# Attention stage in new orders on four engines, with x normalised by ScalarE

**Profiler page.** How to read it: one execution, slowest core, us unless ns; L and a number is a source line. 1 busy time by engine, 2 the same in 40 slices (tenths; PEclk the granted TensorE clock), 3 DMA queues, 4 the chain that set the end, 5 groups by cost and what they waited for, 6 DMA issues and landing times. The chain is left out here.

```text
span 729.0 us, 13632 instructions
## 1 busy us (share of the span) xinstructions
PE 648.1 (89%) x3284; PEld 492.3 (68%) x3284; DVE 576.3 (79%) x1920; ACT 454.1 (62%) x1111; POOL 434.1 (60%) x389
## 2 busy tenths in 40 slices
PE   4678999999999899997839999999999999999991
PEld 2345666666666566674628888888888778777770
DVE  5659998888889888877736787877776579999994
ACT  3556677776767576773426676666666566666661
POOL 3524788777777778777641576767667543333331
PEclk9769999999999999999878999999999999999995
DMA  7701222221211600000012233133310032222221
GB/s 231 309 9 47 67 74 74 73 69 69 69 54 37 212 8 8 8 8 5 4 38 73 89 110 90 62 105 101 101 51 33 33 107 104 95 93 86 86 86 44
DMA packets 29865, 55.12 MB, mean 76 GB/s; under 512 B 6370, under 2 KB 13522, under 8 KB 29826
## 3 DMA queue, kind: packets, MB, share of 16 engines
q1 hardware_dynamic: 23170, 44.11, 18.6%
q0 software_dynamic: 6656, 10.57, 4.1%
HBM read 26.16 MB, written 31.78 MB: 79 GB/s over the span
## 5 line engine op out<-in xcount | busy, mean ns | idle before, releaser
L368 POOL DMA_INDIRECT slot_x<-a_wide,a_slot_now x128 | 133.9, 1046 | 61.2 <-issue 37.0
L1129 POOL DMA_INDIRECT routed_y<-y_rows,dest x80 | 91.7, 1146 | 22.5 <-issue 17.9
L356 POOL TENSOR_TENSOR a_rs<-a_ve,mhalf 128x4 f32<-128x4 f32 (+1 forms) x52 | 67.3, 1295 | 38.2 <-DVE a_ve L774 22.3
L1493 DVE TENSOR_TENSOR hid<-gated,bank 128x512 f32<-128x512 f32 (+1 forms) x96 | 57.2, 596 | 40.5 <-PE bank L1681 30.4
L1309 ACT ACTIVATE gated<-bank 128x512 f32<-128x512 f32 (+1 forms) x96 | 50.6, 527 | 59.9 <-PE bank L1681 58.2
L1679 PE MATMUL bank<-xf_hi,xf_lo 128*128 128x512 f32 (+1 forms) x192 | 71.2, 371 | 1.4 <-DVE xf_lo L1484 1.4
L1453 POOL TENSOR_TENSOR h_lo<-hid,h_hi 128x512 fp32r<-128x512 f32 x24 | 34.2, 1425 | 63.4 <-ACT h_hi L1362 63.4
L1426 POOL TENSOR_TENSOR h_lo<-hid,h_hi 128x512 fp32r<-128x512 f32 (+1 forms) x32 | 32.6, 1018 | 63.4 <-ACT h_hi L1316 60.2
L1680 PE MATMUL bank<-xf_lo,xf_hi 128*128 128x512 f32 (+1 forms) x192 | 69.0, 359 | 0.0
L1681 PE MATMUL bank<-xf_hi 128*128 128x512 f32 (+1 forms) x192 | 68.9, 359 | 0.0
L1369 ACT ACTIVATE gated<-bank 128x512 f32<-128x512 f32 x64 | 37.9, 592 | 38.2 <-PE bank L1748 38.0
(11 more groups left out here) (212 smaller groups left out, 1956.7 us busy)
## 6 DMA issues: line engine op xcount, KB each, us to landing
routed_y<-shared SPq DMA_DIRECT2D x16, 512.0 KB
routed<-routed_y SPq DMA_DIRECT2D x16, 512.0 KB, 3.5
slot_x<-a_wide SPq DMA_DIRECT2D x10, 524.0 KB, 6.6
xg<-slot_x SPq DMA_DIRECT2D x16, 262.0 KB, 2.7
res<-x SPq DMA_DIRECT2D x16, 256.0 KB, 3.0
out<-fin SPq DMA_DIRECT2D x16, 256.0 KB, 2.0
slot_x<-a_wide,a_slot_now POOLq DMA_INDIRECT x128
raw<-rg SPq DMA_DIRECT2D x8, 256.0 KB, 2.8
```

The source lines that it names most:

```text
L356: g.tensor_tensor(dst[:, 0:width], src[:, 0:width], mhalf[:, 0:width], ALU.pow).then_inc(S[done], 1)
L368: g.indirect_dma_start(out=slot_x, out_offset=bass.IndirectOffsetOnAxis(ap=slot_now[q][:, c:c + 1], axis=0), in_=row_of(xf[q], c % J), in_ ...
L1129: g.indirect_dma_start(out=routed_y, out_offset=bass.IndirectOffsetOnAxis(ap=dest[k][:, j:j + 1], axis=0), in_=y_rows[k % 2][:, j * H:(j + ...
L1493: v.tensor_tensor(hid[c % 2][:, 0:n], gated[c % 2][:, 0:n], up_ps[c % 2][:, 0:n], ALU.mult).then_inc(R["r_hid"], 1)
```

**Timings so far.**

| | before |
|---|---|
| median of 3 runs | 731.84 us (731.38 to 732.8) |
| profiled execution, its own time | 730.77 us |
| its span | 729.0 us |
| TensorE matmul busy | 648.1 us (89%) |
| VectorE busy | 576.3 us (79%) |
| ScalarE busy | 454.1 us (62%) |
| GpSimd busy | 434.1 us (60%) |

**Reference program.**

```
def ln(x): return (x - mean(x)) / sqrt(var(x) + 1e-5)
def attention(xn):                      # 16 heads of 8
    q, k, v = split(xn @ w_qkv.T + b_qkv)
    q, k = silu(q), softmax(k, over rows)
    o = q @ (k.T @ v)                   # per head
    o = ln(o) * ln_g + ln_b
    gate = sigmoid((xn @ w_g1.T + b_g1) @ w_g2.T + b_g2)
    return (o * gate) @ w_out.T + b_out
x = x + ln(attention(ln(x)))
f = ln(x)
logits = rms(f) @ router_w.T            # 8 experts, best 2 of each row
shared = (silu(f @ sg) * (f @ su)) @ sd # 128 -> 1024 -> 128
routed = sum over the 2 experts: w * ((silu(f @ rg) * (f @ ru)) @ rd)
                                        # each expert takes its first 1280 rows
x = x + ln(shared + routed)
```

**Patch.** Each engine's list of the first stage is written anew as a step of named jobs, with a lag in batches for each: `live(k)` is true where batch i-k exists, so the jobs of one step belong to batches i+2 to i-4. There are 22 steps in place of 18. ScalarE normalises x with a scale and a bias (VectorE computes the bias, minus mean times scale), where VectorE did it before. The normalised output is turned into `small_ps` in place of `turn_ps`, the ranks go to `turn_ps` in place of `kg_ps`. The output bias is added by one matmul over 33 partitions (its high part in row 0, its low part in row 32) in place of two over one. GpSimd computes the low part of every fourth chunk of the shared expert's hidden values, where it did every second; VectorE has the others. Waits that the lists' order implies are left out in the loop. The weights that only the setup reads lie in `raw` and `shared`.

```diff
-            s_raw = wide[:, 0:3 * IS]
+            s_raw = shared[:, 0:3 * IS]
+            POOL_LOWS = (3,)
             def steps(fori, step):
-                for i in range(4):
+                for i in range(-2, 4):
                     step(i // 2, i, i % 2)
-                with fori(2, B // 2 - 1) as h:
+                with fori(2, (B - 2) // 2) as h:
                     step(h, h * 2, 0)
                     step(h, h * 2 + 1, 1)
-                for i in range(B - 2, B + 2):
+                for i in range(B - 2, B + 4):
                     step(i // 2, i, i % 2)
-            def stages(i):
-
-
-                if not isinstance(i, int):
-                    return (True,) * 7
-                return i < B, 1 <= i <= B, i >= 2, i >= 2, i + 1 < B, i + 2 < B, i >= 3
+            def turns(h, i, q):
+                static = isinstance(i, int)
+                live = lambda lag: not static or 0 <= i - lag < B
+                live_x = lambda lag: not static or 0 <= i - lag < B + 4
+                first = lambda lag: static and i == lag
+                last_of = lambda lag: (q - lag) % 2 == 1
+                chunk = lambda lag, c: (h + (q - lag) // 2, (q - lag) % 2 * 4 + c)
+                return live, live_x, first, last_of, chunk
...
+                def normalise_x(b):
+                    ready(act, "nmr", b + 1)
+                    ready(act, "rs12", b + 1, B + 4)
+                    if isinstance(b, int):
+                        ready(act, "aT_ps", b)
+                        ready(act, "xnT_ps", b)
+                    for j in range(J):
+                        o = nc.scalar.activation(tile_of(xn, j), res[:, ds(b * N + j * H, H)], ACT.Identity,
+                                                 bias=nmr[:, j:j + 1], scale=rs[:, j:j + 1])
+                    o.then_inc(S["xn"], 1)
...
+                def affine_out(b):
+                    ready(act, "onT_ps", b + 1)
+                    if isinstance(b, int):
+                        ready(act, "u", b)
+                    nc.scalar.activation(oa, small_ps[:, :], ACT.Identity, bias=lnb[:, 0:1],
+                                         scale=lng[:, 0:1]).then_inc(S["oa"], 1)
...
+                def shift_of_x(b, q):
+                    ready(v, "rs12", b + 1, B + 4)
+                    if isinstance(b, int):
+                        ready(v, "mv1", b + 1)
+                        ready(v, "xn", b)
+                    means = mv[q][:, :].rearrange("p (j s) -> p j s", s=2)[:, :, 0]
+                    v.scalar_tensor_tensor(out=nmr[:, :], in0=means, scalar=-1.0, in1=rs[:, 0:J],
+                                           op0=ALU.mult, op1=ALU.mult).then_inc(S["nmr"], 1)
...
+                def turn_output(b, rows_done):
+                    ready(pe, "on", b + 1)
+                    if isinstance(b, int):
+                        ready(pe, "aT", b + 1)
+                        ready(pe, "ek", b + 1)
+                        ready(pe, "kvn", b + 1)
+                        ready(pe, "oa", b)
+                    ready(pe, "yr", rows_done, B // 2)
+                    transposes(small_ps, on).then_inc(S["onT_ps"], 1)
+                def projected(b):
+                    ready(pe, "u", b + 1)
+                    if isinstance(b, int):
+                        ready(pe, "on", b + 1)
+                        ready(pe, "res", b)
+                        ready(pe, "ssq_o", b + 1)
+                        ready(pe, "ssq_y", b)
+                    if isinstance(b, int) and b == 0:
+                        pe.wait_ge(S["setup_dve"], 10)
+                    mm(oy_ps[:, :], pick[:, :], bo_parts[:, :].rearrange("p (o h) -> p o h", o=1)
+                       .broadcast_to([LO + 1, J, H]), start=True, stop=False, skip_group_check=True)
+                    for j in range(J):
+                        o = mm(tile_of(oy_ps, j), u[:, j * P:(j + 1) * P], wo_c[:, :],
+                               start=False, stop=(j == J - 1), skip_group_check=True)
+                    o.then_inc(S["y_ps"], 1)
...
```

The new step of TensorE, and then those of VectorE, ScalarE and GpSimd:

```diff
+                    live, live_x, first, last_of, chunk = turns(h, i, q)
+                    if live(3):
+                        down(*chunk(3, 0))
+                    if live(2):
+                        gate(*chunk(2, 0))
+                        logits(i - 2)
+                        up(*chunk(2, 0))
+                    if live(-1):
                         turn_xn(i + 1)
+                    if first(-1):
+                        gate_weights()
+                    if live(4):
+                        if last_of(4):
+                            shared_rows(h + (q - 4) // 2, i)
+                    if live(2):
+                        logits_in_rows(i - 2)
+                    if live(0):
+                        attended(i)
+                    if live(-1):
+                        keys(i + 1)
+                    if live(2):
+                        gate(*chunk(2, 1))
+                        up(*chunk(2, 1))
+                    if live(3):
+                        down(*chunk(3, 1))
+                    if live(2):
+                        gate(*chunk(2, 2))
+                        ranks(i - 2)
+                    if live(-1):
+                        queries(i + 1)
+                    if live(0):
+                        turn_output(i, h + (q - 3) // 2)
+                    if live(3):
+                        down(*chunk(3, 2))
+                    if live(2):
+                        up(*chunk(2, 2))
+                    if live(3):
+                        down(*chunk(3, 3))
+                    if live(-1):
+                        turn_exp(i + 1)
+                    if live(0):
+                        projected(i)
+                    if live(1):
+                        turn_features(i - 1, (q - 1) % 2)
+                    if live(-1):
+                        weighted_x(i + 1)
+                        gating(i + 1)
+                        key_values(i + 1)
+                    if live(2):
+                        gate(*chunk(2, 3))
+                        up(*chunk(2, 3))
...
+                    live, live_x, first, last_of, chunk = turns(h, i, q)
+                    if live(2):
+                        squared_scale(i - 2)
+                    if live(0):
+                        one_over_sum(i)
+                    if live(2):
+                        features(i - 2, h + (q - 2) // 2, (q - 2) % 2)
+                    if live(3):
+                        low(*chunk(3, 0))
+                    if live(-1):
+                        shift_of_x(i + 1, (q + 1) % 2)
+                    if first(-1):
+                        gate_weights_in()
+                    if live(-2):
+                        stats_of_x(i + 2, h + (q + 2) // 2, (q + 2) % 2)
+                    if live(2):
+                        mean_square(i - 2)
+                    if live(3):
+                        hidden(*chunk(3, 2))
+                    if live(0):
+                        weighted_x_in(i)
+                    if live(-2):
+                        moments_of_x(i + 2, (q + 2) % 2)
+                    if live(2):
+                        features_low(i - 2)
+                    if live(1):
+                        variance_of_y(i - 1)
+                    if live(0):
+                        kv_scaled(i)
+                    if live(3):
+                        low(*chunk(3, 1))
+                        low(*chunk(3, 2))
+                        hidden(*chunk(3, 3))
+                    if live(0):
+                        kv_in_heads(i)
+                        kv_centred(i)
+                    if first(0):
                         output_weights()
+                    if live(3):
+                        logit_distance(i - 3)
+                    if live(4):
+                        weights_of(i - 4)
+                    if live(1):
+                        add_residual(i - 1)
+                    if live(2):
+                        hidden(*chunk(2, 0))
+                        logits_in(i - 2)
+                    if live(1):
+                        stats_of_res(i - 1)
+                    if live(2):
+                        top_of(i - 2)
+                    if live(1):
+                        moments_of_res(i - 1)
+                    if live(2):
+                        top_experts(i - 2)
+                    if live(-2):
+                        variance_of_x(i + 2, (q + 2) % 2)
+                    if live(0):
+                        variance_of_out(i)
+                    if live(2):
+                        experts_in_rows(i - 2, (q - 2) % 2)
+                    if live(-1):
+                        key_max(i + 1)
+                    if live(2):
+                        one_hot(i - 2, (q - 2) % 2)
+                    if live(1):
+                        variance_of_res(i - 1)
+                    if live(-1):
+                        key_bias(i + 1)
+                    if live(2):
+                        chosen_experts(i - 2)
```

(205 more changed lines are left out.)

985 lines of the change are left out of this document (423 added, 562 removed).

**After the run.** The edit saved 4.5% of the run time.

The changed kernel takes 696.92 us in the median (695.93 to 702.0, 4 runs), the kernel before 731.61 us (728.93 to 732.8, 4 runs): a ratio of 0.9545, with a 95% interval of 0.949 to 0.9599. The prediction was 717 us, with a range of 703 to 731. The time is 20 us under the forecast and outside the range.

What follows compares the result with a forecast made beforehand. The prediction took TensorE's in-order queue, held up by VectorE and ScalarE, to set the attention stage's pace. From 731.8 us, 17 us gained in the loop less 2 us lost draining gave 717 us, range 703 to 731.

Steps and rivals of the forecast that it cites:

- holds on TensorE's in-order list set the pace: Attention stage: no engine is full; VectorE and ScalarE hold up TensorE's in-order queue about 1.5 us a batch.
- the order was worth more than the work taken away: Attention stage: little work goes; new orders matter more, putting other matmuls between a TensorE product and its use.
- the ranks, out of the bank of the keys, let chains overlap: Attention stage: ranks no longer hold the keys' bank, so chains can overlap; no separate size given.
- the output's new bank: Attention stage: the output is turned into another bank, so chains can overlap; no separate size given.
- the turn falls from 20 to 18.8 us: Attention loop: the period of one batch falls from 20 to about 18.8 us, 17 us over about 14 full batches.
- a floor of 18.2 us: Attention loop: TensorE's busy 18.5 us a batch less 0.35 for a bias matmul, if every hold went.
- 0.6 us of holds: Attention loop: what the expected period of about 18.8 us leaves above TensorE's bound of 18.2 us.
- TensorE bounds the new turn: Attention loop: the new period is bounded by TensorE, at 18.2 us if every hold went.
- the way to a slower kernel that was named: Four re-interleaved queues meet in a cycle, VectorE late for TensorE each turn: half a microsecond a batch, 739 us; slower 0.15.
- a deeper pipeline costs 2 us at its ends: Attention stage's ends: the deeper pipeline needs two more turns to drain, estimated at 2 us lost.
- VectorE's work falls by 0.2 us a turn: Attention loop: VectorE loses normalising x (1.1 us), gains a remainder (0.68 us) and a tiny shift; net about -0.2 us.
- ScalarE's 15.4 us a turn: Attention loop: ScalarE rises from 14.2 to about 15.4 us a batch, with four normalising instructions of about 0.28 us.

**Why the prediction was right in its mechanism and wrong in its size.**

The main cause: in the new lists, with the ranks in another bank, TensorE no longer waits in the loop of the attention stage. It is busy for 162.30 of 162.30 us over nine turns, where it had 13.5 us of waits in 180 us before, and a turn fell from 20.42 to 17.90 us in the mean of twelve; these make 30.2 of the 34.9 us between the two profiled spans. The step of the prediction that failed is the size of this fall: 1.2 us a turn were forecast, 17 us in all, and 2 us were to be lost at the ends. The loop gave 13 us more than its 17, and the ends gained 4.7 us in place of losing 2.

- **That holds on TensorE's in-order list set the pace, and that the order was worth more than the work taken away: right.** All the moved work (x normalised by ScalarE, one bias matmul in place of two, and on GpSimd one remainder less, the low part of a chunk of the shared expert's hidden values) put into the old lists gave 730.1 us, nothing beyond the interval, although VectorE's busy time fell from 161.9 to 150.8 us in 180: the wait for the mask shrank from 9.5 to 0.3 us, and the other waits grew from 4.0 to 11.3. The new lists with the old work took 715.2 us. The parts do not add up to the whole: the moved work and the lists gained 1.0 and 15.9 us alone, 34.7 together, so on top of the new lists the same work was worth 18.3. Moved work pays only where no wait takes its place.

- **That the ranks, out of the bank of the keys, let chains overlap: right, and the part that counts most of those tried alone.** With the ranks alone back in the keys' bank, TensorE waited 12.4 us in ten turns for ScalarE's exponent, and the kernel took 714.1 us, 17 us more. That the output's new bank does the same was wrong: with the output turned into its old bank the kernel took 695.96 us.

- **That the turn falls from 20 to 18.8 us: the term that was mis-sized.** The forecast had a floor of 18.2 us, TensorE's busy 18.5 less a bias matmul, and left 0.6 us of holds on top. Where the turns are even they went from 20.22 to 18.02 us, 2.2 us instead of 1.2: all of the 0.6 us of holds went, the floor was 0.2 us too high, and the turn to start from was 0.2 us longer than the 20.0 that the forecast got by counting nine turns in 180 us (there are 8.9). The floor came out too high because TensorE's busy time is no measure of its work where it is held: with all the moved work in the old lists it was busy for 19.0 us a turn, with the same matmuls in the new lists for 18.0. In the mean of twelve turns the fall is 2.5 us, since one turn of the kernel before was long (21.7 us) and the first of the changed kernel were short; that makes 30.2 us instead of 17.

- **That TensorE bounds the new turn: right.** One more bias matmul, 0.24 us in TensorE's row, made the turn 0.22 us longer and the kernel 5.2 us slower. Four VectorE instructions of 1.1 us put back made the turn only 0.32 us longer; VectorE has 16.1 us of work in a turn of 18. So the way to a slower kernel that was named, VectorE late for TensorE at one point in each turn, did not come.

- **That a deeper pipeline costs 2 us at its ends: wrong in sign.** The opening, up to the exponent of the 4th batch's keys, became 9.8 us shorter, and what follows the 16th batch's exponent 5.1 us longer; together 4.7 us gained instead of 2 lost. With x normalised by VectorE again, and nothing else, 6.3 us of the opening were lost (705.2 us in all). The forecast counted this job only as 1.1 us of VectorE in each loop turn, where it hardly matters; in the opening TensorE's first wait for the normalised x was 1.1 us longer with it, and the 4th exponent 6.3 us later. How it grows from the one to the other is not followed up. The granted clock is not ruled out as a part of the 9.8 us: from 30 to 50 us it was 0.50 and 0.57 of full speed before (1.2 GHz in the main) and 1.00 and 0.66 after, where TensorE had been busy for 5.7 and 5.9 of the 10 us ahead of that. Against it speaks that with the moved work in the old lists it was 0.77 and 0.55, and the 4th exponent started at 69.67 us, as before.

- **That VectorE's work falls by 0.2 us a turn: wrong, it fell by 2.0, from 18.1 to 16.1.** The forecast took each duration as fixed. The one-hot of the experts took 1.31 us before, beside a remainder of GpSimd that ended with it, and takes 0.29 now; the product of kv with the head mask went from 0.57 to 0.29 us. The new lists do this by themselves: with the old work in them VectorE was busy for 16.2 us a turn and the one-hot was short, with both remainders on GpSimd. It is not the cause of the gain: with the moved work in the old lists the one-hot was as short (0.19 us an instruction where it was 0.69) and the turn no shorter; and with the ranks back in the keys' bank VectorE had 16.0 us of work in a turn of 19.26.

- **ScalarE's 15.4 us a turn became 15.9.** The forecast took the four instructions from the squares, 0.28 us each; with a scale and a bias read from memory they take 0.54 us. ScalarE had room for it.

The old work in the new lists is 18.3 us slower than the change, 4.8 us more than the bias matmul (5.2) and the normalising (8.3) that are part of it. The third part, the remainder on GpSimd, was not run alone, but the trace shows where it costs: the part behind the last exponent is 6.6 us longer, because GpSimd's last scatter, and with it TensorE's start on the experts, comes 7 us later. In the loop it costs nothing that can be seen: where the turns are even, the old work makes them 0.47 us longer, the bias matmul alone 0.24 and the normalising alone 0.26.

What stays open: how much of the lists' gain is the order alone, since the old lists with the ranks in the new bank were not tried. With the new lists and the ranks in the old bank a turn was 19.26 us, so of the 2.52 us a turn 1.16 came without the new bank (with the moved work) and 1.36 with it. How the opening's 9.8 us divide among the order, the normalising and the clock is open too.

**What to carry to other kernels.**

When several in-order engines hold one another up, taking work off any of them moves the wait to the next place; write the lists so that between a product of the bounding engine and its use stands enough other work of that engine, and look for the result that has to wait for a bank. Take as the floor of a turn what the bounding engine does with no hold at all (its busy time in a trace with holds was 1 us a turn more than that here), and ask for each hold what could be left of it, before adding a margin for waits. Price the opening by itself: an instruction that is free in a full loop can stand in the chain of the first batches.

**What the runs showed of the hardware.**

- A VectorE instruction with two inputs from memory can last until GpSimd's elementwise instruction beside it has ended: two one-hot instructions took 1.31 us beside a subtraction over 128x512 of 1.27 us on GpSimd, and 0.28 us beside a power over 128x4 of 1.04 us. So what GpSimd runs matters, and not only that it runs; whether the size of its operand or the operation counts is not shown.
- ScalarE's instruction over 128x128 takes 0.29 us in the squares, with constants for scale and bias, and 0.54 us with both read per partition. The changed kernel's rows show four of them in 1.71 us. The Trainium skill, "ScalarE: Activation LUTs", section "What ACT_TABLE_LOAD costs", gives 186 ns and 0.833 ns an element, and about 93 ns more for each such operand, which is an estimate of 293 and 479 ns here; the trace has 291 and 478 to 569.
- TensorE's busy time is not its work: the same matmuls, about 102 in a turn at a granted clock of 1.00, were 19.0 us of busy time a turn in lists that hold TensorE and 18.0 in lists that do not. A second bias matmul right behind the first added 0.24 us to the row, where one alone takes 0.49.
- The changed kernel's times spread from 695.93 to 702.0 us, those of the kernel before from 728.93 to 732.8. The loop's turn was the same to 0.1 us in two profiled kernels with the same work, the changed one (17.90) and the one with the output in its old bank (17.97); where the spread comes from is not shown.
